# W_out of the scan layer in high and low halves, multiplied in three fp32r passes

### Which function is being tuned?

```python
# L = 112 tokens, 2 of 16 sequences on each core; the scan layer (32 heads of 64, 8 groups, state 32)
def mixer(hidden_states, W_in, b_in, ..., norm_w, W_out, b_out, mup_vector):
    zxbcdt = (hidden_states @ W_in + b_in) * mup_vector
    ...                                    # z, x, B, C, dt; convolution of 4 taps, silu, softplus
    states = lax.associative_scan(combine, (a, db), axis=1)[1]
    y = jnp.einsum('blhps,blhs->blhp', states, Ch) + D_param[None, None, :, None] * x
    y = y.reshape(Bb, Ll, D_SSM) * jax.nn.silu(z)             # D_SSM = 2048
    yg = y.reshape(Bb, Ll, G, D_SSM // G)                     # G = 8
    var = jnp.mean(yg * yg, axis=-1, keepdims=True)
    y = (yg * lax.rsqrt(var + EPS)).reshape(Bb, Ll, D_SSM) * norm_w
    return y @ W_out + b_out                                  # W_out: 2048 x 512

x = x + mixer(_layernorm(x), ...)
x = x + cross_attention(_layernorm(x), ctx_1024, ...)         # 16 heads of 128, 8 key/value heads, 375 context rows
x = x + mixture_of_experts(_layernorm(x), ...)                # 8 experts of 352 (top 2) and a shared one of 1408
```

### What does the change do?

The 16 W_out units join the list of parted units, so they take places in the ring, a high half on ScalarE and a low half on GpSimd, no earlier than two slots before their use and not before scan step 0. The weighed values are written rounded as `yz_hi`, and VectorE makes `yz_lo` from `yz`, `norm_w` and `yz_hi`, behind the addition of the group before. The output product takes the three passes of `matmul_split`. A raw buffer with W_out units is now free once they are parted, not when they are multiplied.

```diff
--- before.py
+++ after.py
@@ -118,7 +118,7 @@
 assert len(STREAM) % PIECE == 0 and sorted(STREAM) == sorted(u for _, _, used in SLOTS for u in used)
 
 
-PARTED = [u for u in STREAM if u[0] != "out"]
+PARTED = list(STREAM)
 PLACE = {u: i for i, u in enumerate(PARTED)}
 
 
@@ -131,9 +131,8 @@
     out, least = {}, 0
     for i, u in enumerate(PARTED):
         s = used_in[PARTED[i - NRING]] + 1 if i >= NRING else (0 if i < NSTART else 1)
-        piece = INDEX[u] // PIECE - NRAW
-        if piece >= 0:
-            s = max([s] + [used_in[v] + 1 for v in STREAM[piece * PIECE:(piece + 1) * PIECE] if v[0] == "out"])
+        if u[0] == "out":
+            s = max(s, used_in[u] - 2, SLOT_NO[("scan", 0)])
         least = max(least, s)
         out.setdefault(least, []).append(u)
     return out
@@ -261,7 +260,8 @@
     mix = ms("mix", [T, 2, NB, NH, T])
     x_dt = ms("x_dt", [T, 2, NB, NH, HP])
     yz = ms("yz", [P, 2, GJ, TOK])
-    weighed = ms("weighed", [P, 2, GJ, TOK])
+    yz_hi = ms("yz_hi", [P, 2, GJ, TOK], F32R)
+    yz_lo = ms("yz_lo", [P, 2, GJ, TOK], F32R)
     square = ms("square", [P, GJ, TOK])
     squares = ms("squares", [P, TOK])
     ones = ms("ones", [P, 1])
@@ -347,7 +347,7 @@
     cb_done, cb_out = sem("cb_done"), sem("cb_out")
     steps_done, seg_done, decay_done, mix_done = (sem(n) for n in ("steps_done", "seg_done", "decay_done", "mix_done"))
     x_turned, x_dt_done, y_done, skip_done, gate_done = (sem(n) for n in ("x_turned", "x_dt_done", "y_done", "skip_done", "gate_done"))
-    weighed_done, square_done, squares_done, var_done, mean_done = (sem(n) for n in ("weighed_done", "square_done", "squares_done", "var_done", "mean_done"))
+    yz_hi_done, yz_lo_done, square_done, squares_done, var_done, mean_done = (sem(n) for n in ("yz_hi_done", "yz_lo_done", "square_done", "squares_done", "var_done", "mean_done"))
     log_done, rstd0_done, newton, r_done, group_added, added = (sem(n) for n in ("log_done", "rstd0_done", "newton", "r_done", "group_added", "added"))
     mask_done, valid_done = sem("mask_done"), sem("valid_done")
     q_done, q_hi_done, q_lo_done = sem("q_done"), sem("q_hi_done"), sem("q_lo_done")
@@ -407,10 +407,7 @@
         eng.wait_ge(hi_done[HI_ENGINE[unit]], HI_COUNT[unit])
 
     def wait_raw_read(eng, unit):
-        if unit[0] == "out":
-            eng.wait_ge(*used_up(unit))
-        else:
-            wait_split(eng, unit)
+        wait_split(eng, unit)
 
     def wait_split(eng, unit):
         eng.wait_ge(lo_done[LO_ENGINE[unit]], LO_COUNT[unit])
@@ -688,7 +685,7 @@
                 ins.then_inc(var_done, 1)
 
             def mixer_out(g):
-                pe.wait_ge(weighed_done, GJ * (g + 1))
+                pe.wait_ge(yz_lo_done, GJ * (g + 1))
                 for b in range(NB):
                     if g >= 1:
                         pe.wait_ge(group_added, NB * (g - 1) + b + 1)
@@ -697,8 +694,9 @@
                     for j in range(GJ):
                         unit = ("out", GJ * g + j)
                         if b == 0:
-                            wait_loaded(pe, unit)
-                        ins = pe.matmul(acc[b][0:T, :], weighed[:, g % 2, j, tok(b)], raw(unit), start=j == 0, stop=j == GJ - 1)
+                            wait_split(pe, unit)
+                        ins = matmul_split(pe, acc[b][0:T, :], yz_hi[:, g % 2, j, tok(b)], yz_lo[:, g % 2, j, tok(b)], hi(unit), lo(unit),
+                                           j == 0, j == GJ - 1)
                     ins.then_inc(r_done, 1)
 
 
@@ -1057,8 +1055,8 @@
                 if g >= 2:
                     act.wait_ge(r_done, NB * (g - 1))
                 for j in range(GJ):
-                    act.activation(weighed[:, g % 2, j, :], yz[:, g % 2, j, :], ACT.Copy,
-                                   scale=norm_w[:, GJ * g + j:GJ * g + j + 1]).then_inc(weighed_done, 1)
+                    act.activation(yz_hi[:, g % 2, j, :], yz[:, g % 2, j, :], ACT.Copy,
+                                   scale=norm_w[:, GJ * g + j:GJ * g + j + 1]).then_inc(yz_hi_done, 1)
 
             def roots(g):
                 act.wait_ge(var_done, g + 1)
@@ -1492,7 +1490,8 @@
                 dve.wait_ge(skip_done, GJ * (g + 1))
                 dve.wait_ge(drained, CHUNK_NO[("z", GJ * g + GJ - 1)] + 1)
                 if g >= 2:
-                    dve.wait_ge(weighed_done, GJ * (g - 1))
+                    dve.wait_ge(yz_hi_done, GJ * (g - 1))
+                    dve.wait_ge(yz_lo_done, GJ * (g - 1))
                     dve.wait_ge(square_done, g - 1)
                 dve.tensor_tensor(yz[:, g % 2].rearrange("p j t -> p (j t)"), banks[Y_BANKS[g % 2]][:, 0:GJ * TOK],
                                   zs[:, GJ * g:GJ * (g + 1), :].rearrange("p j t -> p (j t)"), ALU.mult).then_inc(gate_done, 1)
@@ -1515,6 +1514,16 @@
                     dve.scalar_tensor_tensor(x[:, b, :], acc[b][0:T, :], rstd[:, v, b:b + 1], x[:, b, :],
                                              ALU.mult, ALU.add).then_inc(added if g == NG - 1 else group_added, 1)
 
+            def gated_lo(g):
+
+                if g >= 2:
+                    dve.wait_ge(r_done, NB * (g - 1))
+                for j in range(GJ):
+                    n = GJ * g + j
+                    dve.wait_ge(yz_hi_done, n + 1)
+                    dve.scalar_tensor_tensor(yz_lo[:, g % 2, j, :], yz[:, g % 2, j, :], norm_w[:, n:n + 1], yz_hi[:, g % 2, j, :].bitcast(F32),
+                                             ALU.mult, ALU.subtract).then_inc(yz_lo_done, 1)
+
             dve.wait_ge(dt_step, 9)
             times_dt(0)
             for b in range(NB):
@@ -1529,6 +1538,7 @@
                 split(("scan", s))
                 if s >= 1:
                     add_group(s - 1)
+                gated_lo(s)
                 if s == 5:
 
                     dve.wait_ge(mask_in, 16)
```

### What did one profiled run look like?

How to read it: one execution, slowest core, us unless ns; L and a number is a source line. 1 busy time by engine, 2 the same in 40 slices (tenths; PEclk the granted TensorE clock), 3 DMA queues, 4 the chain that set the end, 5 groups by cost and what they waited for, 6 DMA issues and landing times.

```text
span 404.3 us, 7821 instructions; the slowest of 8 cores (397.8 to 404.3 us)
## 1 busy us (share of the span) xinstructions
PE 392.4 (97%) x2766; PEld 345.7 (85%) x2766; DVE 272.6 (67%) x669; ACT 236.0 (58%) x559; POOL 123.1 (30%) x134
## 2 busy tenths in 40 slices
PE   6999999799999999999999999999999999999996
PEld 5999999555545998899999998799999999999994
DVE  4799996677786754654454467659977687767642
ACT  3797875555554675865666676356555555555430
POOL 4580003057544075774656676100000000000000
PEclk9888999899999899999999999999999999999889
DMA  8985672020404624032222224024755655565201
GB/s 210 269 257 172 219 232 81 0 79 2 147 11 157 234 79 156 16 143 78 82 78 82 78 89 148 1 80 157 238 197 191 219 176 174 214 207 184 79 0 45
DMA packets 11941, 53.19 MB, mean 132 GB/s; under 512 B 2016, under 2 KB 2896, under 8 KB 11904
## 3 DMA queue, kind: packets, MB, share of 16 engines
q1 hardware_dynamic: 11488, 52.47, 40.3%
q10 hardware_dynamic: 416, 0.23, 0.2%
HBM read 52.24 MB, written 0.46 MB: 130 GB/s over the span
## 4 chain that ended last, share of the span: by engine, by line
PE 92%; DVE 3%; ACT 2%; DMA 1%; issue 1%; SPq 0%; ACTq 0%; DVEq 0%
PE bank L191 25%; PE bank L192 24%; PE bank L193 24%; PE bank L701 7%; PE bank L649 3%; PE bank L789 2%; PE bank L675 2%; DMA x<-in_x_dram 1%; PE bank L723 1%; PE bank L687 1%; PE bank L661 1%; PE bank L549 1%; PE bank L560 1%; DVE xn L1363 1%; ACT w_hi L930 1%
## 5 line engine op out<-in xcount | busy, mean ns | idle before, releaser
L191 PE MATMUL bank<-xt,w_hi 128*128 128x224 f32 x476 | 134.3, 282 | 1.0 <-DVE q_lo L1568 1.0
L192 PE MATMUL bank<-xt,w_hi 128*128 128x224 f32 x476 | 133.1, 280 | 0.0
L193 PE MATMUL bank<-xt,w_lo 128*128 128x224 f32 x476 | 132.8, 279 | 0.0
L930 ACT ACTIVATE w_hi<-w_raw 128x512 fp32r<-128x512 f32 x176 | 101.1, 623 | 1.0 <-DMA w_raw<-in_w_dram 0.9
L191 PEld LDWEIGHTS bank<-xt,w_hi 128*128 128x128 f32 x476 | 93.7, 197 | 4.6 <-issue 2.1
L192 PEld LDWEIGHTS bank<-xt,w_hi 128*128 128x128 f32 x476 | 93.7, 197 | 1.7 <-issue 0.2
L193 PEld LDWEIGHTS bank<-xt,w_lo 128*128 128x128 f32 x476 | 93.8, 197 | 0.0
L1202 POOL TENSOR_TENSOR w_lo<-w_raw,w_hi 128x512 fp32r<-128x512 f32 x55 | 70.4, 1297 | 53.9 <-ACT w_hi L930 53.8
L1329 DVE TENSOR_TENSOR w_lo<-w_raw,w_hi 128x512 fp32r<-128x512 f32 x121 | 78.7, 704 | 0.7 <-ACT w_hi L930 0.7
L1171 ACT ACTIVATE silu<-bank 128x224 f32<-128x224 f32 x33 | 11.8, 357 | 55.2 <-PE bank L193 55.2
L1703 DVE TENSOR_TENSOR scaled<-silu,scale 128x224 f32<-128x224 f32 (+3 forms) x41 | 15.9, 388 | 29.9 <-ACT silu L1171 29.8
(11 more groups left out here) (196 smaller groups left out, 745.2 us busy)
## 6 DMA issues: line engine op xcount, KB each, us to landing
w_raw<-in_w_dram SPq DMA_DIRECT2D x63, 768.0 KB, 4.5
w_raw<-in_w_dram SPq DMA_DIRECT2D x3, 256.0 KB, 6.6
c_raw<-in_ctx_t_dram SPq DMA_DIRECT2D x2, 376.0 KB, 6.7
x<-in_x_dram SPq DMA_DIRECT2D x2, 224.0 KB, 4.1
out_dram<-x SPq DMA_DIRECT2D x2, 224.0 KB, 2.5
b_out<-in_b_out_dram SPq DMA_DIRECT2D x1, 224.0 KB, 12.0
par<-in_par_dram ACTq DMA_DIRECT2D x1, 148.0 KB, 4.2
mask_raw<-in_mask_dram SPq DMA_DIRECT2D x1, 82.0 KB, 11.7
```

Of the source, the lines that this page charges most:

```text
L191: pe.matmul(out, w_hi, x_hi, start=start, stop=False)
L192: pe.matmul(out, w_hi, x_lo, start=False, stop=False)
L193: return pe.matmul(out, w_lo, x_hi, start=False, stop=stop)
L930: act.activation(hi(unit), raw(unit), ACT.Copy).then_inc(hi_done["act"], 1)
```

### How fast was the old version?

| | |
|---|---|
| median of 3 runs | 405.27 us (404.97 to 406.19) |
| the profiled execution | 406.09 us; slowest core's span 404.3 us |
| TensorE busy, share of span | 392.4 us, 97% |
| VectorE, ScalarE, GpSimd busy | 272.6, 236.0, 123.1 us |
| first and last sum of squares of the scan on GpSimd start at | 82.36 and 124.69 us |
| 101.0 to 107.8 us (one scan step) | TensorE 6.80, VectorE 5.08, ScalarE 3.77, GpSimd 1.77 us busy |
| 130.4 to 150.0 us (behind the scan) | TensorE 19.60 us busy, granted clock 0.86 |
| the chain of waits, by engine | TensorE 92%, VectorE 3%, ScalarE 2% |

### Did it help?

Slower: a run takes 3.0% more time than it did.

The changed kernel takes 417.6 us against 405.7 us in the runs beside it: ratio 1.0298, 95% interval 1.0254 to 1.0342. That is 11.9 us slower, outside the predicted range of 401.5 to 412 us. The profiled execution took 418.64 us, its slowest core (6) 416.7 us.

The account below looks back on a forecast made before the run. The prediction took the ScalarE and VectorE loop, at 6.2 us just over TensorE's 6.1 us a step, as the limit. Scan +2.5 us, query splits +1.1 us, a little back from the clock: +3 us, 408.3 us, range 401.5 to 412.

Parts of the forecast that it names:

- The product gets shorter: A scan group's output product: twelve fp32r passes in about 2.8 us instead of 3.53 us, 6 us off TensorE in all.
- The gain is not kept: Scan: with two splits the loop of ScalarE and VectorE turns in 6.2 us, seven turns sum to 46.8 us against 42.3.
- Added operations were priced alone: Scan: VectorE's two low halves of the weighed values cost about 0.45 us each, by the nearest operation.
- GpSimd was counted as free: Scan: steps with four or six splits were priced at ScalarE's 0.61 us per high half; GpSimd's low halves got no time.
- The end of the scan: Shorter last product gives back 0.75 us, and about 1 us of TensorE's backlog goes too.
- The splits ahead of the queries: Behind the scan, ScalarE's splits ahead of the first queries go from four in 2.18 us to six, +1.1 us.
- a clock term: A little may come back from TensorE's clock; no size was given.
- the rival: Scan step 3, a follow-up's rival: VectorE waits for instructions landing behind a weight load near 106 us; no chance given.

### Why was the prediction wrong?

The largest part of the loss, 5.6 of 12.2 us, was contention that the forecast did not have in it. The change gives VectorE an operation, the low half of the weighed values, that reads two large operands from SBUF. GpSimd now almost never pauses in that stage (from 82.9 to 111.2 us of the slowest core never for more than 0.6 us), and its low halves of W_out, steps and sums read two SBUF operands as well. The two engines hold each other up. With the gated values moved to PSUM, so that VectorE's operation reads one operand from SBUF, and every other operation kept, the kernel took 408.1 us where the changed one took 413.7 us beside it, of which at most 0.7 us is ScalarE's quicker reading. Without GpSimd's low halves of W_out it stood 7.7 us above the kernel before, without VectorE's operation 6.6 us, where the changed kernel stands about 12 us above it: taking away either partner was enough. The turns of the loop (from one square of ScalarE to the next, seven in all) say the same: they sum to 49.0 to 50.3 us on every core of the changed kernel, profiled twice, and to 44.3 to 44.5 us on every core of the three kernels just named.

Point by point:

- **The product gets shorter: right.** Forecast 2.8 us for twelve passes in place of 3.53 us; measured 2.88 us. A step with two splits turned in 5.99 us with TensorE busy throughout (6.00 of 6.00 us from 115 to 121 us), where TensorE's work was forecast at 6.1 us.
- **The gain is not kept, since ScalarE and VectorE form a loop: right in kind, its size too high.** Forecast were turns that sum to 46.8 us, against 42.3 us before. Without the contention, the same plan of splits ran in 6.93, 6.62, 6.62, 5.99, 6.22, 7.97 and 4.01 us, together 44.4 us, on the kernel with gated values in PSUM: 2.1 us more than before, where 4.5 us were forecast. The two large turns stand where they were forecast: the first, with four splits, and the sixth, with six.
- **Added operations were priced alone: this step failed.** The forecast took 0.45 us for each of VectorE's new operations from a row whose operation reads one operand from SBUF and one from PSUM. The median is indeed 0.45 us, but one in scan step 3 took 3.49 us on the slowest core and four others (2.3 us for a pair on two), and the turn behind it took 9.79 us where 6.2 us were forecast. GpSimd's operations in the scan took 3.7 us more than with the gated values in PSUM. The sum of the turns became 50.0 us.
- **GpSimd was counted as free: this step failed too.** The forecast priced the six and four splits only on ScalarE (0.61 us each), while a low half on GpSimd takes about 1.25 us, in the same queue as the sums of squares that TensorE waits for. The sum of group 6 started 1.2 us after its square was complete and took 1.32 us, TensorE waited 3.55 us for it, and the last sum started 2.8 us after its square. With the gated values in PSUM and the splits of key, value and query units put off, so that steps 5 and 6 split two units each, the kernel came to 1.0070 of the one before from 1.0155: 3.4 us at 401.8 us.
- **The end of the scan was to give back 1.75 us (a shorter last product and some of TensorE's backlog): wrong in sign.** From the last square to the first key product it took 5.7 us before and 11.3 us after on the slowest core (7.8 us on the core that was slowest before). The last low halves stand on VectorE behind the addition of group 6, which waits for a late product, and after TensorE's wait of 3.55 us its passes ran at 1.2 GHz (granted clock 0.56 from 131.4 to 136.6 us), 0.43 us apart in place of 0.23. The last two products took 4.9 and 4.4 us on the slowest core, where 2.88 us is the time at the upper level: by these rows the clock had about 3.6 us in it there (an estimate), and less on other cores, of which the one named above had eight slow passes and not eighteen. Filling TensorE's waits with products of zeros kept the upper level on core 0 but delayed the last product: 415.9 us, 14.2 us above the kernel before, no gain. How much of the whole loss is the clock's is open.
- **The splits ahead of the queries were to add 1.1 us: not seen.** The run of splits on the chain grew from four in 2.18 us to five in 2.70 us, where six were forecast, but from the first key product to the end the time did not grow (271.4 to 274.6 us on the eight cores before, 271.5 to 273.2 us after).

Without the contention the kernel took 408.1 us, on a chip where the kernel before took 401.5 us. That this is near the forecast of 408.3 us is chance: it is +6.6 us and not +3 us. The forecast's own terms (4.5 us of turns, less 1.75 us at the end, and 1.1 us ahead of the queries) add up to 3.85 us; it was rounded down for a clock term without a size. Of the 12.2 us, about 5.6 go with the contention, 3.4 to 3.9 with the bursts of splits (by the ratios and by the medians, on two chips), and 2.7 to 2.8 us (0.7%) are left: the scan is 1.3 us longer than before (49.4 against 48.1 us), and the rest was not traced.

The Trainium skill, "SBUF — State Buffer", section "Who interferes with whom", says that a VectorE instruction with two SBUF inputs contends with a GpSimd instruction that reads SBUF, and that one with at most one such input, outside the 2-port modes, does not. The trace and the run with the gated values in PSUM agree: up to 3.49 us with two, never over 0.45 us with one. The Trainium skill, "SBUF — State Buffer", section "Summary: rules for kernel authors", says that the second one to issue is blocked until the first finishes. Here the wait was longer: the 3.49 us, from 105.86 to 109.35 us, outlast any one instruction of GpSimd (1.25 us a low half). GpSimd ended a step, a sum of squares and two low halves in that time, one right behind the other, so by the measurement an engine that works without pauses can keep the other out for more than one instruction.

### What carries over to other kernels?

Before an operation is added to VectorE, look at where its large operands lie and at what GpSimd does in the same microseconds; leaving one operand in PSUM was worth 5.6 us here. A helper engine with 35% busy time is not free where its queue holds something the bottleneck waits for: price each burst of side work by the engine that takes longest for it, and see which short operation stands behind it. Taking away each of two suspects in turn, and finding that either one removes the same loss, points to an interaction rather than to one of them; here an edit that removed neither, but only their meeting, then settled it.

### What had not been expected of the hardware

- Contention goes both ways and unevenly. Mostly GpSimd gave way, by 0.5 to 0.9 us, about what the two `yz_lo` take (0.81 us): on the slowest core sums of squares took 1.32 and 1.49 us in place of 0.67, and two steps 2.75 us in place of 1.82. In scan step 3 VectorE gave way, by 3.0 us and then 0.7 us, and once more behind the loop (1.45 us in place of 0.45, at 137.6 us).
- The wait of about 3.5 us stood in scan step 3 on 16 of the 32 cores of the four kernels profiled with both operations and with `yz` in SBUF. On core 6 of the changed kernel a load of instructions runs from 108.75 to 109.78 us, across the end of the long `yz_lo`. That coincidence was the rival; the stall vanished when only the place of an operand was changed, with such a load still in the step.
- The wait of 3.5 us does not set the loss by itself: cores of the changed kernel that had it and cores that did not differ by no more than 1.3 us in the sum of their turns.
- ScalarE's square of 128 x 448 took 0.54 to 0.55 us from PSUM and 0.58 us from SBUF, and two weighings 0.78 and 0.84 us.
